# Where tiles are turned in a layer-norm, state-space scan and feed-forward kernel: from DMA to TensorE at the start, from TensorE to DMA in the scan and the output projection

## What was changed

- The first four layer-norm tiles are turned by TensorE into ps6 and ps7 and copied to XNP by VectorE, and no longer by DMA. A fourth load buffer LNU3 lets the fourth tile load at once; the weight loads of the prefix now wait for that load. To make room, CONVW and CONVB move beside XN, and the prefix weights lie row for row in XN, so that the turned loads of XN at the prefix's end wait for one matmul group less.
- The turned dt weights go to ps6, and the first pair of a chunk no longer waits for the WTQ copy.
- In the scan, x and B come turned from DRAM by two DMA transposes a unit; four TensorE transposes and the VectorE copy a unit go. The load of CSREP now stands behind the wait for the unit two back, as ECSREP's did.
- In the output projection, 15 of 16 rows of tiles are turned by one DMA each into OUTT and added by VectorE in one instruction of 2048 columns; the last row stays on TensorE.
- The semaphore N_RB is merged into N_LN.

```diff
@@ -104,8 +104,6 @@
         M1C = sb("M1C", [128, 128], BF16)
         SLNEG = sb("SLNEG", [128, 128], BF16)
         ONES1 = sb("ONES1", [1, 128], BF16)
-        CONVW = sb("CONVW", [128, 48, 4], F32)
-        CONVB = sb("CONVB", [128, 48], F32)
         DTBIAS2 = sb("DTBIAS2", [128, 1], F32)
         DTBIAS = DTBIAS2[0:64, :]
         AH = sb("AH", [64, 1], F32)
@@ -137,14 +135,16 @@
         es_a = ExitStack()
         XN = alloc(es_a)("XN", [128, 16, TM + 16], BF16)
 
-        XNF = XN[:].rearrange("p k t -> p (k t)")
-        WPF = [XNF[:, 2048 * u:2048 * (u + 1)].rearrange("p (k m) -> p k m", k=16) for u in range(16)]
+        WPF = [XN[:, u, 16:16 + TM].rearrange("p (k m) -> p k m", k=16) for u in range(16)]
+        CONVW = alloc(es_a)("CONVW", [128, 48, 4], F32)
+        CONVB = alloc(es_a)("CONVB", [128, 48], F32)
         WPDT = alloc(es_a)("WPDT", [128, 16, 64], BF16)
         CARRY = [alloc(es_a)(f"CARRY{i}", [128, 16, 3], BF16) for i in range(2)]
 
         with ExitStack() as st:
             sp_ = alloc(st)
             LNX.append(sp_("LNX2", [128, DM], BF16))
+            LNU.append(sp_("LNU3", [128, DM], F32))
             LNQ = sp_("LNQ", [128, DM], BF16)
             LNST = [sp_(f"LNST{p}", [128, 8], F32) for p in range(3)]
             RAW = [sp_(f"RAW{i}", [128, LCP + 4], BF16) for i in range(3)]
@@ -180,7 +180,7 @@
             HPB = [sp_(f"HPB{i}", [128, 512], BF16) for i in range(2)]
             H1T = [sp_(f"H1T{i}", [128, TM], BF16) for i in range(2)]
             DCALL = sp_("DCALL", [64, NCH], BF16)
-            XBL = [sp_(f"XBL{i}", [128, 4, 256], BF16) for i in range(2)]
+            XBL = [sp_(f"XBL{i}", [128, 2, 256], BF16) for i in range(2)]
             CCB = [sp_(f"CCB{i}", [128, 8, 256], BF16) for i in range(2)]
             XBT = [sp_(f"XBT{i}", [128, 4, 128], BF16) for i in range(2)]
             WTT = sp_("WTT", [128, NCH, 64], BF16)
@@ -228,6 +228,8 @@
             sp_("GAP2", [128, 5248], BF16)
             YNA = sp_("YNA", [128, 16, TM], BF16)
             OUTF = [sp_(f"OUTF{i}", [128, 16, 128], F32) for i in range(2)]
+            sp_("GAP3", [128, 2048], BF16)
+            OUTT = sp_("OUTT", [128, 16, 128], BF16)
         YN = [YNA, YNB]
         PS = [es.enter_context(nc.psum_tensor(f"ps{i}", [128, 512], F32)) for i in range(8)]
 
@@ -259,7 +261,7 @@
 
         def sp_consts(s):
             s.dma_start(out=IDENT[:], in_=ident_c).then_inc(C_ID, 16)
-            for k in range(3):
+            for k in range(4):
                 ln_load(s, k)
             for dst, src in CONSTS:
                 s.dma_start(out=dst, in_=src).then_inc(C_LD, 16)
@@ -311,13 +313,15 @@
             return None
 
         LAG_TP, LAG_ST = 4, 7
-        LN_LD = sems("LN_LD", 3)
+        LN_LD = sems("LN_LD", 4)
         LN_SUM = sem("LN_SUM")
         LN_NV = sem("LN_NV")
         LN_RST = sem("LN_RST")
         LN_NRM = sem("LN_NRM")
         LN_TD = sems("LN_TD", 3)
         XN_LD = sem("XN_LD")
+        LN_TP = sem("LN_TP")
+        LN_EV = sem("LN_EV")
         P_WC = sems("P_WC", 4)
         P_MM = sem("P_MM")
         P_EV = sem("P_EV")
@@ -343,9 +347,9 @@
         def ln_load(s, k):
             if k < NLN:
                 src, t0, _, _ = LN[k]
-                if k >= 3:
-                    s.wait_ge(LN_NRM, k - 2)
-                s.dma_start(out=LNU[k % 3][:], in_=src[t0:t0 + 128, :]).then_inc(LN_LD[k % 3], 16)
+                if k >= 4:
+                    s.wait_ge(LN_NRM, k - 3)
+                s.dma_start(out=LNU[k % 4][:], in_=src[t0:t0 + 128, :]).then_inc(LN_LD[k % 4], 16)
 
 
         def ln_turn(s, k):
@@ -361,28 +365,28 @@
         def wait_turned_ln(e, k):
 
             for slot in range(3):
-                if k >= slot:
-                    e.wait_ge(LN_TD[slot], 16 * ((k - slot) // 3 + 1))
+                cnt = sum(j % 3 == slot for j in range(4, k + 1))
+                if cnt:
+                    e.wait_ge(LN_TD[slot], 16 * cnt)
 
         def sp_prefix(s):
-            for k in range(4):
-                ln_turn(s, k)
-                ln_load(s, k + 3)
+            for k in range(4, 8):
+                ln_load(s, k)
             for n in range(NST):
                 if n >= 1 and (n - 1) % 17 in NORM_AT:
                     k = ln_tile(n - 1, NORM_AT[(n - 1) % 17])
                     if k is not None:
                         ln_turn(s, k)
-                        ln_load(s, k + 3)
+                        ln_load(s, k + 4)
             wait_turned_ln(s, NLN - 1)
             for k in range(16):
-                s.wait_ge(P_MM, 17 * (NCHP - 1) + 2 + min(k + 1, 15))
+                s.wait_ge(P_MM, 17 * (NCHP - 1) + 2 + k)
                 s.dma_start_transpose(out=XN[:, k:k + 1, 16:16 + TM], in_=xn_scr[:, 128 * k:128 * (k + 1)]
                                       ).then_inc(XN_LD, 16)
             s.wait_ge(XN_LD, 16 * 16)
 
         def pool_prefix(g):
-            g.wait_ge(LN_LD[0], 32)
+            g.wait_ge(LN_LD[3], 16)
             g.dma_start(out=WPDT[:], in_=d_windt).then_inc(C_PL, 16)
             for n in range(-4, NST + LAG_ST):
                 u = n + 4
@@ -421,11 +425,19 @@
             weigh_x(g, P)
             decay_state(g, P)
 
+        def pe_ln(t, k, h):
+            t.wait_ge(LN_NRM, k + 1)
+            if k >= 1:
+                t.wait_ge(LN_EV, 2 * k - 1 + h)
+            ins = None
+            for j in range(8):
+                ins = t.transpose(ptb(6 + h)[:, j * 128:(j + 1) * 128],
+                                  LNX[k % 3][:, (8 * h + j) * 128:(8 * h + j + 1) * 128], IDENT[:])
+            ins.then_inc(LN_TP, 1)
+
         def pe_pair_tp(t, P):
             t.wait_ge(P_SL, 2 * P + 2)
-            if P % 8 == 0:
-                t.wait_ge(G_WT, P // 8 + 1)
-            else:
+            if P >= 1:
                 t.wait_ge(G_EV, P)
             ins = None
             for e in range(2):
@@ -446,12 +458,18 @@
 
         def pe_prefix(t):
             t.wait_ge(C_ID, 16)
+            for k in range(4):
+                pe_ln(t, k, 0)
+                pe_ln(t, k, 1)
             t.wait_ge(C_PL, 32)
             for n in range(NST + LAG_ST):
                 c, idx = divmod(n, 17)
                 if n < NST:
                     if idx == 0:
-                        wait_turned_ln(t, 5 * c + 2 if c else 3)
+                        if c:
+                            wait_turned_ln(t, 5 * c + 2)
+                        else:
+                            t.wait_ge(LN_EV, 8)
                     else:
                         u = 16 * c + idx - 1
                         if c == 0:
@@ -475,9 +493,9 @@
                     if idx == 5:
                         t.wait_ge(DT_W, c + 1)
                         if c >= 1:
-                            t.wait_ge(G_EV, 8 * c)
+                            t.wait_ge(G_WT, c)
                         for blk in range(4):
-                            ins = t.transpose(ptb(5)[:, blk * 64:(blk + 1) * 64], WBFP[:, blk * 128:(blk + 1) * 128],
+                            ins = t.transpose(ptb(6)[:, blk * 64:(blk + 1) * 64], WBFP[:, blk * 128:(blk + 1) * 128],
                                               IDENT[0:64, 0:64])
                         ins.then_inc(DT_TP, 1)
                 if pair_at(n, LAG_TP) is not None:
@@ -487,12 +505,12 @@
 
         def act_ln_stat(a, k):
             p = k % 3
-            a.wait_ge(LN_LD[p], 16 * (k // 3 + 1))
+            a.wait_ge(LN_LD[k % 4], 16 * (k // 4 + 1))
             if k >= 1:
                 a.wait_ge(LN_SUM, 2 * k)
-            a.activation(LNQ[:], LNU[p][:], AF.Copy, accum_out=LNST[p][:, 0:1]).then_inc(LN_SUM, 1)
+            a.activation(LNQ[:], LNU[k % 4][:], AF.Copy, accum_out=LNST[p][:, 0:1]).then_inc(LN_SUM, 1)
             a.wait_ge(LN_SUM, 2 * k + 1)
-            a.activation(LNQ[:], LNU[p][:], AF.Square, accum_out=LNST[p][:, 1:2]).then_inc(LN_SUM, 1)
+            a.activation(LNQ[:], LNU[k % 4][:], AF.Square, accum_out=LNST[p][:, 1:2]).then_inc(LN_SUM, 1)
 
         def act_ln_rstd(a, k):
             p = k % 3
@@ -593,9 +611,11 @@
         def dve_ln_norm(v, k):
             p = k % 3
             v.wait_ge(LN_RST, 2 * k + 2)
-            if k >= 3:
-                v.wait_ge(LN_TD[p], 16 * (k // 3))
-            v.tensor_scalar(LNX[p][:], LNU[p][:], LNST[p][:, 2:3], LNST[p][:, 5:6],
+            if k >= 7:
+                v.wait_ge(LN_TD[p], 16 * sum(j % 3 == p for j in range(4, k - 2)))
+            elif k >= 3:
+                v.wait_ge(LN_TP, 2 * (k - 2))
+            v.tensor_scalar(LNX[p][:], LNU[k % 4][:], LNST[p][:, 2:3], LNST[p][:, 5:6],
                             ALU.subtract, ALU.mult).then_inc(LN_NRM, 1)
 
         def dve_conv(v, n):
@@ -625,6 +645,10 @@
             for k in range(4):
                 dve_ln_var(v, k)
                 dve_ln_norm(v, k)
+                for h in range(2):
+                    v.wait_ge(LN_TP, 2 * k + h + 1)
```

(134 more changed lines are left out.)

## What the kernel has to compute

```python
def layer(u, ...):                                   # u: (2, 8192, 2048)
    xn = _layernorm(u, axis=-1)
    s = _L0_attn_ref(xn, ...)                        # recurrent branch
    g = _silu(_L0_ffn_ref(xn, ...))                  # feed-forward branch
    return u + s * g

def _L0_attn_ref(u, ...):
    zxbcdt = u @ W_in.T
    z, xBC, dt = jnp.split(zxbcdt, [D_INNER, D_INNER + CONV_DIM], axis=-1)
    xBC = jax.nn.silu(causal_conv4(xBC))
    x, B, C = jnp.split(xBC, [D_XB, 2 * D_XB], axis=-1)
    dt = jax.nn.softplus(dt + dt_bias)
    y = _chunked_scan(xh, dt, A, Bh, Ch, D) * jax.nn.silu(z)
    y = groupwise_rms_norm(y) * norm_weight
    return y @ W_out.T

def _L0_ffn_ref(input, ...):
    x = fwht(input * SU_ug) / SCALE
    x = jax.nn.silu(x @ W_gate.T * sc_gate) * (x @ W_up.T * sc_up)
    x = fwht(x * SU_dp) / SCALE
    return x @ W_down.T * sc_dp
```

## The kernel as it stood

| | |
|---|---|
| median of three runs | 5626.69 us |
| the profiled execution's own time | 5635.43 us |
| span of its slowest core (core 2) | 5633.9 us |
| spans of the other cores | 5590.4 to 5626.7 us |
| busy, of the span: PE / DVE / ACT / POOL | 5381.8 / 2521.4 / 2385.7 / 675.1 us |
| prefix, 400 to 800 us: PE / DVE / ACT busy | 374.25 / 308.17 / 360.04 us of 400, granted clock 0.96 |
| 0 to 60 us: PE busy | 0 us |
| scan and gate/up projections, 2050 to 3900 us: PE busy | 1820.24 us of 1850, granted clock 1.00, DMA share 0.48 |
| output projection, 5000 to 5600 us: PE busy | 593.01 us of 600, granted clock 0.99, DMA share 0.62 |

### Profiler output for the unedited kernel

How to read it: one execution, slowest core, us unless ns; L and a number is a source line. 1 busy time by engine, 2 the same in 40 slices (tenths; PEclk the granted TensorE clock), 3 DMA queues, 4 the chain that set the end, 5 groups by cost and what they waited for, 6 DMA issues and landing times.

```text
span 5633.9 us, 78404 instructions; the slowest of 8 cores (5590.4 to 5633.9 us)
## 1 busy us (share of the span) xinstructions
PE 5381.8 (96%) x27745; PEld 2546.5 (45%) x28241; DVE 2521.4 (45%) x2808; ACT 2385.7 (42%) x3577; POOL 675.1 (12%) x806
## 2 busy tenths in 40 slices
PE   3899999899999999999999999999999999999999
PEld 1444444345554444444444444444444444444444
DVE  3677777465661242555555555555532113111111
ACT  4898888233333212433333333343343335332100
POOL 1455555100000000000000000000010000000000
PEclk9999999899999999999999999999999999999999
DMA  8654444533333333445454544554466667658554
GB/s 149 119 108 108 105 110 99 104 75 79 76 77 76 74 75 97 126 130 127 124 133 128 133 121 127 132 129 125 112 186 140 140 142 205 138 139 232 134 127 113
DMA packets 449390, 686.78 MB, mean 122 GB/s; under 512 B 158322, under 2 KB 332146, under 8 KB 428530
## 3 DMA queue, kind: packets, MB, share of 16 engines
q1 hardware_dynamic: 391746, 429.39, 26.8%
q0 software_dynamic: 54576, 251.94, 23.7%
q10 hardware_dynamic: 2688, 0.40, 0.0%
HBM read 706.28 MB, written 143.40 MB: 151 GB/s over the span
## 4 chain that ended last, share of the span: by engine, by line
PE 85%; ACT 4%; issue 4%; DMA 3%; SPq 2%; DVE 1%; ACTq 0%; POOL 0%; DVEq 0%; POOLq 0%
PE ps L736 20%; PE ps L1021 16%; PE ps L1029 15%; PE ps L1361 15%; PE ps L1494 8%; PE ps L472 5%; ACT LNQ L493 1%; SPq L359 1%; PE ps L1035 1%; DMA WD<-wdown_blk 1%; PE ps L1338 1%; PE ps L1000 1%; ACT XBC L509 1%; DMA LNU<-u_pfx 1%; SPq L380 1%
## 5 line engine op out<-in xcount | busy, mean ns | idle before, releaser
L736 PE MATMUL ps<-XN,WB 128*128 128x512 bf16 (+2 forms) x5570 | 1106.6, 360 | 3.4 <-issue 0.2
L1021 PE MATMUL ps<-X,WGT 128*128 128x512 bf16 x3995 | 916.8, 381 | 17.7 <-issue 7.1
L1029 PE MATMUL ps<-X,WUP 128*128 128x512 bf16 x4016 | 919.0, 379 | 4.2
L736 PEld LDWEIGHTS ps<-XN,WB 128*128 128x128 bf16 x5632 | 550.6, 98 | 556.7 <-issue 0.4
L472 PE MATMUL ps<-XNP,XN 128*128 128x512 bf16 x3001 | 707.2, 387 | 22.9 <-DMA XN<-win_blk 18.9
L1205 DVE SCALAR_TENSOR_TENSOR HPB<-ps,WUS,GTT 128x512 bf16<-128x512 f32 x256 | 192.1, 750 | 965.1 <-PE ps L1035 962.3
L1029 PEld LDWEIGHTS ps<-X,WUP 128*128 128x128 bf16 x4096 | 400.8, 98 | 483.3
L1021 PEld LDWEIGHTS ps<-X,WGT 128*128 128x128 bf16 x4096 | 391.3, 98 | 476.1 <-issue 15.0
L1361 PE MATMUL ps<-X2A,WD 128*128 128x512 bf16 x2010 | 474.3, 382 | 12.2 <-DMA WD<-wdown_blk 7.5
L472 PEld LDWEIGHTS ps<-XNP,XN 128*128 128x128 bf16 x3072 | 302.0, 100 | 381.6 <-issue 52.7
L610 DVE SCALAR_TENSOR_TENSOR ps<-RAW,CONVW,ps 128x512 f32<-128x512 bf16 x576 | 433.6, 753 | 76.3 <-ACT ps L544 33.7
(11 more groups left out here) (176 smaller groups left out, 5543.7 us busy)
## 6 DMA issues: line engine op xcount, KB each, us to landing
CSREP<-cs_scr SPq DMA_DIRECT2D x64, 1024.0 KB, 5.2
WD<-wdown_blk POOLq DMA_DIRECT2D x32, 2048.0 KB, 15.3
LNU<-u_pfx SPq DMA_DIRECT2D x48, 1024.0 KB, 6.3
WB<-win_blk POOLq DMA_DIRECT2D x80, 512.0 KB, 5.2
WGT<-wgate_blk POOLq DMA_DIRECT2D x64, 512.0 KB, 6.3
WUP<-wup_blk POOLq DMA_DIRECT2D x64, 512.0 KB, 6.3
ECSREP<-ecs_scr SPq DMA_DIRECT2D x64, 512.0 KB, 5.2
h_scr<-H1T SPq DMA_DIRECT2D x63, 512.0 KB, 3.2
```

Of the source, the lines that this page charges most:

```text
L736: ins = t.matmul(PS[n % 4][:, 0:w], WB[(i - 1) % 3][:, k, :], XN[:, k, 12 + o:12 + o + w], start=(k == 0), stop=(k == 15))
L1021: ins = t.matmul(PS[bank_g(n)][:, :], WGT[p][:, k, :], X1[:, k, cols], start=(k == 0), stop=(k == 15))
L1029: ins = t.matmul(PS[bank_u(n)][:, :], WUP[p][:, k, :], X1[:, k, cols], start=(k == 0), stop=(k == 15))
```

## Expected

TensorE was taken to bound the kernel, at 5381.8 of 5633.9 us, except where it waits. Gains of 45, 45, 14, 13 and 2 us, less 2 us, were summed to 117 us, forecasting 5510 us, range 5468 to 5555 us.

## Timing with the edit

Change in run time: -1.3%.

The changed kernel takes 5555.32 us in the median of four executions, the kernel before, with a fourth execution of its own, 5626.05 us; the ratio is 0.9873, 95% interval 0.9853 to 0.9892. That is 71 us less, where 117 us were forecast, and 0.3 us past the upper end of the range (5468 to 5555 us).

A forecast was written before the change was run, and what follows sets the result against it.

The forecast's parts named there:

- The start: Before the first matmul at 77.83 us: four load buffers and turning the first layer-norm tiles on TensorE take off 45 us.
- the later weight waits of the first chunk stay: First prefix chunk: TensorE's later waits for weights remain after the earlier start; no size of their own given.
- The wait for the WTQ copy: Prefix chunks: TensorE waits about 3 us twelve times; wait and slow stretch cost about 6 us, 4 counted a chunk, 45 us.
- The 0.45 us it set against 1.01 us: Prefix, behind the WTQ wait: at the lower clock eight transposes take 1.01 us, against 0.45 us elsewhere.
- ScalarE takes over: Prefix chunks: ScalarE, busy 67 us of a 74.5 us chunk, soon becomes the limit, so only 4 us a chunk count.
- The scan: Scan stage: 64 groups of four transposes, 0.22 us of TensorE each, go; 14 us gained.
- The strongest other side: Scan: DMA turns clog SyncE's queue, late loads stall VectorE and TensorE, 3 us per unit, 190 us, time about 5700 us.
- The output projection: Output projection: 60 groups of four transposes, 0.22 us of TensorE each, go; 13 us gained.
- the tail: End of the output projection: the 2048-column add ahead of the last tiles takes 2 us back.
- The earlier XN loads: End of the prefix: XN loads issued earlier give 2 us.

## Afterwards

### Why the prediction was right in direction and too large in size

The change does gain, and by the three mechanisms that were named; the gain is 71 us (ratio 0.9873, interval 0.9853 to 0.9892) and not 117. The main cause of it: TensorE starts 39 us earlier, of which the first chunk takes 15 back; chunks 2 to 11 gain 21 us; and TensorE is rid of turns worth 14 us in the scan stage and 12 us in the output projection. Made alone on the kernel before, the start gave 32 us, the separate bank for the turned dt weights 13 us and the turns by DMA 25 us in the mean of the cores, 70 us together.

**The start: forecast 45 us, got 39, and 24 after the first chunk. The step that failed is "the later weight waits of the first chunk stay", as the only cost of the first chunk.** The weight waits did not stay, they shrank; what came is a wait that the forecast put at nothing, that of TensorE's state matmul, through VectorE, for ScalarE, which itself waits for the load of a layer-norm tile of the second chunk. In the mean of the eight cores:

| first chunk, us | its length | TensorE waits for weights | TensorE's state matmul waits | ScalarE waits for a tile's load |
|---|---|---|---|---|
| kernel before | 79.7 | 7.3 | 0 | 5.7 |
| changed kernel | 95.1 | 4.5 | 18.3 | 23.6 |
| the start alone | 98.0 | 5.3 | 17.8 | 25.2 |
| changed, second chunk's tiles copied unturned in 256-byte pieces | 98.0 | 5.9 | 17.7 | 24.8 |
| changed, the same in 4096-byte pieces | 88.4 | 17.5 | 0 | 0.1 |
| changed, half of the weight blocks loaded | 72.8 | 4.2 | 0.2 | 1.1 |

The forecast had also read one core, the slowest, whose first chunk took 93.8 us already before; the others took 70 to 87 us. On that core the new wait took the place of the old one (18.9 us for weights before, 18.6 us for the state matmul after) and the chunk did not grow (92.5 us).

The cause has two layers, both in the DMA engines. First, SyncE's queue: while the weight loads run, the transposes for the second chunk, in packets of 256 bytes, get one packet in for each weight packet of mostly 4096 bytes (469 and 470 in 10 us), and the issue of the first of them holds the queue for 40 us; the load behind it comes late, and ScalarE stands still 22 us. The Trainium skill gives the rule for such sharing in DMA: Bandwidth & Descriptors, section Queues, rings and completion order: each DMA engine goes round the queues that have work for it and changes between them at packet boundaries. The counts of this trace, one for one, agree with it if each packet of the profile is one such turn. Copying these tiles in the same small pieces without turning them left the chunk at 98.0 us, so the turning is not to blame; in pieces of 4096 bytes the issues took under 1 us, ScalarE's wait went, and the chunk took 88.4 us. Second, the weight loads' own bytes: the same loads must now land within a shorter time, and with ScalarE's wait out of the way TensorE waited 17.5 us for weights instead; with half of the weight blocks left out the chunk took 72.8 us and both waits were small. There is also a stretch of 10 to 12 us in which hardly any DMA packet starts; some 12 of the 40 us of that first issue lie in it, and the longest wait for weights (11.8 us, with the 4096-byte pieces) comes right behind one. How much of the growth is due to it, and what causes it, is open; the kernel before has it too.

The 45 us themselves were 6 us too many: a tile of the start takes 5.4 us, not the 4.4 us of ScalarE's two passes, since VectorE's variance of a tile is queued behind the copies of the tile ahead, and those wait for TensorE. Over four tiles that is some 4 of the 6 us.

**The wait for the WTQ copy (the turned dt weights, copied out of the bank they shared with the turned pairs): forecast 4 us a chunk, 45 us; got 13 us with that part alone, and 21 us in chunks 2 to 11 of the whole change.** Most of the rest of the 21 us comes from the start: with the start alone these chunks took 7 us less, most of it in the first two, whose tiles are loaded earlier. The step that failed is twofold. The forecast took one slow chunk for all. Behind a wait of 3.0 us TensorE's clock fell to its lower level in 39 of 72 chunks (mean granted clock of the chunk 0.95 and 75.1 us in 16 of them, 0.98 and mostly 73.9 us in 23) and not at all in 33 (1.00, mostly 72.2 us). (The 0.45 us it set against 1.01 us for eight transposes is a row that ends where the next group starts; such a group takes 0.61 us in full.) And it rightly feared that ScalarE takes over, but priced that too low: a chunk's first pair now goes at once, 3 us earlier, but the second waits 1.9 us for ScalarE's silu and comes only 1.1 us earlier, so 1.1 us is gained where the clock had held and up to 3.9 us where it had not, 2.0 us in the mean. ScalarE held the old wait as well, since the WTQ copy stood behind a variance that waits for its statistics. With the statistics passes cut to a sixteenth of their columns the wait went and the chunk took 68.0 us instead of 71.1, next to TensorE's own 67.6 us. That shows both what held the wait and that 3 us a chunk are still there.

**The scan: forecast 14 us, got 14.0.** 64 times four transposes at 0.22 us. TensorE had next to no idle time in this stage to absorb it (busy 1966.89 of 1972 us on core 3 before), and 128 small DMA transposes delayed nothing that it waits for. The strongest other side, turns by DMA clogging the SyncE queue, did happen, but in the first chunk of the prefix, where the DMA engines were full, and by a transpose that was there before.

**The output projection: forecast 13 us less 2 for the tail, got 11.7.** At the end the 2048-column add takes 2.28 us ahead of the last four adds and TensorE's last turns wait 3.8 us for it.

**The earlier XN loads: forecast 2 us, not seen** (last chunk and passage to the main projection 108.8 us before, 110.0 us after, where cores differ by up to 10 us).

### What to carry to other kernels

An earlier start is worth its full time only if what the next stage needs from DMA comes earlier too, on every engine and not only on the one that starts; count the bytes and the packets that have to land in the shortened stretch, and read them on several cores. Work on a path with two engines that are each about 90% busy gains little from removing a wait on one: find what is waited for next; here it left 1.1 us of a wait of 3.0 us as gain. Where TensorE has no idle time at all, each microsecond of work taken from it is a microsecond of the kernel.

### What the runs showed of the hardware

- Two DMA queues share the engines packet for packet: 470 packets of mostly 4096 bytes and 469 of 256 bytes in 10 us. A queue of small packets beside one of large packets gets a small share of the bytes (0.12 of 1.82 MB), and with the large ones gone it runs about ten times as fast (1555 packets in 3 us).
- The long time moves to whichever issue stands next: with transposes it was the transpose's own issue (40.46 us), with a plain copy the load behind it (42.53 us). With pieces of 4096 bytes both took under 1 us.
- The same wait of 3.0 us in the same program was followed by the lower clock level in 39 of 72 chunks (23 with a mean granted clock of 0.98, 16 with 0.95) and not in the other 33; the lower level began between 1 us before the end of that wait and 2 us behind it. Behind waits of 1.9 to 2.1 us, some 7 us later in the chunk, the lower level came in 5 of 72, all of them fifth chunks.
- For 10 to 12 us of the first chunk DMA packets of 4096 bytes mostly took 4 to 7 us each, and 10 GB/s moved (core 6, 66 to 76 us); why is open.
